# Rotary halves in paired tiles instead of swapped projections, in the last stage of a transformer kernel

**Profile.** The page is one execution under the profiler, slowest core; times in us unless marked ns, Lnnn a source line. Parts: engine busy times, 40 slices in busy tenths (PEclk is TensorE's granted clock), DMA queues, the critical chain, the costliest instruction groups (busy, mean ns, idle before and its releaser), DMA issues. The chain is left out here.

```text
span 678.5 us, 9402 instructions; the slowest of 8 cores (669.3 to 678.5 us)
## 1 busy us (share of the span) xinstructions
PE 556.6 (82%) x3428; PEld 233.5 (34%) x3428; DVE 419.8 (62%) x698; ACT 375.1 (55%) x639; POOL 169.2 (25%) x166
## 2 busy tenths in 40 slices
PE   4756666828798888898999986899988897899986
PEld 2101111315333334343444431122212445644664
DVE  4998998854438862553454458899921566355642
ACT  3999999923333553324522221688865576446624
POOL 4977785400111110000100010010000364036310
PEclk9999996968897999999999995799966999998887
DMA  9400007153943000000850004000000020002000
GB/s 251 152 0 1 1 0 217 32 171 78 297 139 94 1 1 1 0 1 0 305 171 0 0 14 150 1 1 1 1 1 1 1 63 1 1 16 47 2 1 15
DMA packets 12574, 37.90 MB, mean 56 GB/s; under 512 B 1456, under 2 KB 7856, under 8 KB 12016
## 3 DMA queue, kind: packets, MB, share of 16 engines
q1 hardware_dynamic: 11120, 33.11, 15.4%
q10 hardware_dynamic: 640, 2.10, 1.5%
q0 software_dynamic: 768, 2.10, 1.3%
HBM read 27.60 MB, written 7.60 MB: 52 GB/s over the span
## 5 line engine op out<-in xcount | busy, mean ns | idle before, releaser
L1384 POOL TENSOR_TENSOR a_dmg<-a_d_pad 128x1856 f32<-128x1856 f32 (+3 forms) x24 | 91.4, 3833 | 31.1 <-PE PS L1484 22.7
L1114 ACT ACTIVATE a_probs<-PS 128x512 f32<-128x512 f32 x128 | 67.1, 606 | 32.8 <-PE PS L1019 32.2
L1673 DVE SCALAR_TENSOR_TENSOR a_bond<-a_a_pad,a_pos,PS 128x464 f32<-128x464 f32 (+3 forms) x128 | 83.0, 714 | 0.2
L1174 DVE TENSOR_REDUCE a_mx<-PS 128x2 f32<-128x1024 f32 x64 | 74.2, 1218 | 5.0 <-PE PS L1008 4.9
L453 ACT ACTIVATE m_silu<-PS 128x512 f32<-128x512 f32 x43 | 25.5, 597 | 65.8 <-PE PS L392 65.8
L1571 ACT ACTIVATE a_dmg<-a_dmg,w_a 128x1856 f32<-128x1856 f32 (+3 forms) x32 | 61.2, 1913 | 0.2 <-DVE a_dmg L1686 0.2
L537 DVE TENSOR_TENSOR m_prod<-m_silu,PS 128x512 f32<-128x512 f32 x43 | 29.5, 687 | 51.0 <-ACT m_silu L453 35.4
L1564 ACT ACTIVATE a_bond<-a_bond 128x1856 f32<-128x1856 f32 (+3 forms) x32 | 58.3, 1822 | 1.9 <-DVE a_bond L1673 1.9
L1484 PE MATMUL PS<-a_dmg,w_a_later 128*32 128x464 f32 (+3 forms) x256 | 35.1, 621 | 22.7 <-ACT a_dmg L1571 22.5
L1484 PE MATMUL PS<-a_bond,w_a_later 128*32 128x464 f32 (+3 forms) x256 | 35.7, 630 | 19.6 <-ACT a_bond L1564 19.5
L392 PE MATMUL PS<-X,w_m 128*128 128x512 f32 x86 | 45.4, 610 | 1.7 <-ACT m_silu L453 1.7
(11 more groups left out here) (348 smaller groups left out, 967.7 us busy)
## 6 DMA issues: line engine op xcount, KB each, us to landing
w_f<-f_f_dram SPq DMA_DIRECT2D x1, 5453.0 KB, 23.0
w_m<-m_f_dram SPq DMA_DIRECT2D x1, 4640.0 KB, 18.1
scratch<-a_probs SPq DMA_DIRECT2D x8, 512.0 KB, 3.4
w_m<-m_f_dram SPq DMA_DIRECT2D x1, 2692.5 KB, 18.5
a_band<-scratch SPq DMA_DIRECT2D x8, 256.0 KB, 5.8
a_band<-scratch ACTq DMA_DIRECT2D x8, 256.0 KB, 6.6
f_v_even<-f_v POOLq DMA_DIRECT2D x16, 128.0 KB, 2.3
a_q_str<-strip_scratch SPq DMA_DIRECT2D x2, 768.0 KB, 5.0
```

Source lines behind the costliest of these rows:

```text
L1114: act.activation(probs[:, step % RING, j, :], PS[:, 4 + v % 3, :], ACT.Exp).then_inc(exped, 1)
L1174: dve.tensor_reduce(mx[:, g % 2, tt, 2 * pr:2 * pr + 2], PS[:, bank:bank + 2, :], AX, ALU.max, negate=True).then_inc(maxed, 1)
L1384: pool.tensor_tensor(dmg[:, n % RING, :, t0:], later, own, ALU.subtract).then_inc(dmg_in, 1)
L1673: m = dve.scalar_tensor_tensor(bond[:, n % RING, c, t0:], a_pad[:, g, d + t0:d + T], pos[:, d:d + 1], PS[:, OWN_A, t0:], ALU.add, ALU.subt ...
```

**Timings so far.**

| quantity | value |
|---|---|
| median of 3 runs | 681.27 us (680.22, 681.27, 700.22) |
| profiled execution, its own time | 680.29 us |
| its span, slowest core | 678.5 us (all cores 669.3 to 678.5) |
| PE, VectorE, ScalarE, GpSimd busy | 82%, 62%, 55%, 25% of the span |
| PE busy and granted clock, 540 to 545 us | 5.00 us of 5.00, 1.00 |
| PE busy and granted clock, 605 to 615 us | 10.00 us of 10.00, 0.81 |
| step of back-to-back 128x512 VectorE operations, from 534.26 us | 0.66 us (starts 534.26, 534.92, 535.58, 536.24) |
| GpSimd's 128x512 addition (L1959) beside VectorE | 1.57 us |
| GpSimd's DMA issues (L1949, L1950) | 0.53 and 0.52 us |
| w_f load | 5453.0 KB, 23.0 us to landing |

**Computes.**

```python
def l2norm(t):
    return t / jnp.clip(jnp.linalg.norm(t, axis=-1, keepdims=True), 1e-12)
def rotate_half(x):
    x1, x2 = jnp.split(x, 2, axis=-1)
    return jnp.concatenate([-x2, x1], axis=-1)
def rotary_xpos(q, k):
    ...
    q = q * cos * scale + rotate_half(q) * sin * scale
    k = k * cos / scale + rotate_half(k) * sin / scale
    return (q, k)
def _layer(x, wqkv, qs, ksc, wo, lg, lb, w1, b1, w2, b2):
    h = shift_token(x)
    q, k, v = jnp.split(h @ wqkv, 3, axis=-1)
    q, k, v = (to_heads(q), to_heads(k), to_heads(v))
    q = l2norm(q) * qs
    k = l2norm(k) * ksc
    q, k = rotary_xpos(q, k)
    o = local_attention(q, k, v)        # QK_SCALE 8, softmax over 128 keys
    x = x + o @ wo
    h = layernorm(shift_token(x)) * lg + lb
    a, g = jnp.split(h @ w1 + b1, 2, axis=-1)
    return x + (a * gelu(g)) @ w2 + b2
```

**Change tried.** Halves in tiles of their own.

A tile now holds one rotary half (32 channels) of four heads, and a pair of tiles both halves of them, so that the partner of a channel is in the same partition of the other tile. The order is q of heads 0 to 3, k of heads 0 to 3, q of heads 4 to 7, k of heads 4 to 7. The swapped projections go. Each projected tile is multiplied twice, by cosine for its own half and by sine for the other; GpSimd adds a pair in one operation, and one normalisation works on a pair. The squares of a pair are added in one PSUM bank. The result goes to `staged`, and eight DMAs of 32 partitions per pair, issued by SyncE, put it into `q` and `k`, where both halves of a head lie together as before. Scores wait for these DMAs. A single bank holds v. The setting up of scales has twelve small operations instead of eight.

```diff
-    LAYERS, HALVES, TILES = 2, 2 * TT, 8
+    LAYERS, HALVES, PAIRS = 2, 2 * TT, 4
-    SCORES_AT = TILES
+    SCORES_AT = PAIRS
+        straight = s.sb(f"{tag}_straight", [P, 3, 2, T])
+        crossed = s.sb(f"{tag}_crossed", [P, 3, 2, T])
+        staged = s.sb(f"{tag}_staged", [P, PAIRS, 2, T])
+        sq = s.sb(f"{tag}_sq", [P, 2, 2, T])
...
         @block.sync
+            for u in range(LAYERS):
+                for m in range(PAIRS):
+                    sp.wait_ge(qk_ready, at(u, PAIRS, m + 1))
+                    for part in range(2):
+                        for j in range(4):
+                            low = 64 * (j % 2) + 32 * part
+                            tile = 2 * (m // 2) + j // 2
+                            to = k[low:low + 32, tile, 64:64 + T] if m % 2 else q[low:low + 32, tile, :]
+                            sp.dma_start(to, staged[32 * j:32 * j + 32, m, part, :]).then_inc(moved[m], 16)
...
         @block.gpsimd
-                    if tick < TILES:
+                    if tick < PAIRS:
+                        g = u * PAIRS + tick
+                        pool.wait_ge(straight_ready, 2 * (g + 1))
+                        pool.wait_ge(crossed_ready, 2 * (g + 1))
+                        pool.tensor_tensor(straight[:, g % 3, :, :], straight[:, g % 3, :, :], crossed[:, g % 3, :, :],
+                                           ALU.add).then_inc(rotated, 1)
-                    for tt in V_AT.get(tick - 1, ()):
-                        shift_v(u, tt)
+                    if tick < TT:
+                        shift_v(u, tick)
...
         @block.tensor
+                g = u * PAIRS + m
                 if m >= 2:
-                    pe.wait_ge(crossed_ready, g - 1)
-                pe.matmul(PS[:, swap_bank(m), :], W[f"qk_sw{u}"][:, bass.ts(ORDER[m], P)], h[:, :],
-                          start=True, stop=True).then_inc(swapped, 1)
+                    pe.wait_ge(crossed_ready, 2 * (g - 1))
+                    pe.wait_ge(sq_ready, 2 * (g - 1))
+                for part in range(2):
+                    pe.matmul(PS[:, pair_bank(m) + part, :], W[f"qk{u}"][:, bass.ts(2 * m + part, P)], h[:, :],
+                              start=True, stop=True).then_inc(projected, 1)
...
             def norm_sums(u, m):
+                g = u * PAIRS + m
+                if m >= 2:
+                    pe.wait_ge(log_ready, g - 1)
+                for part in range(2):
+                    pe.wait_ge(sq_ready, 2 * g + part + 1)
+                    mm = pe.matmul(PS[:, sums_bank(m), :], W["head_ones"], sq[:, m % 2, part, :],
+                                   start=(part == 0), stop=(part == 1))
+                mm.then_inc(summed, 1)
...
             def scores(u, n):
+                if tt == 0:
+                    pe.wait_ge(moved[2 * side], 128 * (u + 1))
+                    pe.wait_ge(moved[2 * side + 1], 128 * (u + 1))
...
                 for tick in range(TICKS):
-                    if tick < TILES:
+                    if tick < PAIRS:
                         project(u, tick)
-                    for tt in V_AT.get(tick, ()):
-                        make_v(u, tt)
-                    if 0 <= tick - 1 < TILES:
+                    if 0 <= tick - 1 < PAIRS:
                         norm_sums(u, tick - 1)
+                    if tick < TT:
+                        make_v(u, tick)
...
         @block.scalar
             def square(u, m):
+                g = u * PAIRS + m
                 if g >= 2:
                     act.wait_ge(summed, g - 1)
-                act.activation(sq[:, m % 2, :], PS[:, qk_bank(m), :], ACT.Square).then_inc(sq_ready, 1)
+                for part in range(2):
+                    act.wait_ge(crossed_ready, 2 * g + part + 1)
+                    act.activation(sq[:, m % 2, part, :], PS[:, pair_bank(m) + part, :], ACT.Square)\
+                       .then_inc(sq_ready, 1)
...
                 for tick in range(TICKS):
-                    if tick < TILES:
+                    if tick < PAIRS:
                         square(u, tick)
-                    for tt in V_AT.get(tick, ()):
-                        keep_v(u, tt)
-                    if 0 <= tick - 1 < TILES:
+                    if 0 <= tick - 1 < PAIRS:
                         invert_norm(u, tick - 1)
+                    if tick < TT:
+                        keep_v(u, tick)
...
         @block.vector
+            def rotate(u, m, part):
+                g, kind = u * PAIRS + m, m % 2
+                dve.wait_ge(projected, 2 * g + part + 1)
+                if g >= 3:
+                    dve.wait_ge(qk_ready, g - 2)
+                    dve.wait_ge(rotated, g - 2)
+                own = scale[:, u, part, kind:kind + 1]
+                other = scale[:, u, 2 * part, kind:kind + 1]
+                src = PS[:, pair_bank(m) + part, :]
+                dve.scalar_tensor_tensor(straight[:, g % 3, part, :], src, own, W["cos"][:, bass.ts(kind, T)],
+                                         ALU.mult, ALU.mult).then_inc(straight_ready, 1)
+                dve.scalar_tensor_tensor(crossed[:, g % 3, 1 - part, :], src, other, W["sin"][:, bass.ts(kind, T)],
+                                         ALU.mult, ALU.mult).then_inc(crossed_ready, 1)
...
             def normalise(u, m):
-                to = q[:, i, :] if i < 4 else k[:, i - 4, 64:64 + T]
-                dve.scalar_tensor_tensor(to, rnorm[:, m % 2, :], 1e12, straight[:, g % 3, :], ALU.min, ALU.mult)\
+                own = rnorm[:, m % 2, :].rearrange("p (o t) -> p o t", o=1).to_broadcast([P, 2, T])
+                dve.scalar_tensor_tensor(staged[:, m, :, :], own, 1e12, straight[:, g % 3, :, :], ALU.min, ALU.mult)\
                    .then_inc(qk_ready, 1)
...
                 for tick in range(TICKS):
-                    if tick < TILES:
-                        keep_straight(u, tick)
-                        cross(u, tick)
-                    if 0 <= tick - NORM_LAG < TILES:
+                    if 0 <= tick - NORM_LAG < PAIRS:
                         normalise(u, tick - NORM_LAG)
+                    if tick < PAIRS:
+                        rotate(u, tick, 0)
+                        rotate(u, tick, 1)
...
-    f.add("head_ones", np.kron(np.eye(2), np.ones((64, 64))).astype(np.float32))
+    f.add("head_ones", np.kron(np.eye(4), np.ones((32, 32))).astype(np.float32))
```

More of the change, by code:

```diff
@@ L1830, in local_ffn @@
         v_even = s.sb(f"{tag}_v_even", [P, TT, T])
-        straight = s.sb(f"{tag}_straight", [P, 3, T])
-        crossed = s.sb(f"{tag}_crossed", [P, 3, T])
-        sq = s.sb(f"{tag}_sq", [P, 2, T])
+        straight = s.sb(f"{tag}_straight", [P, 3, 2, T])
+        crossed = s.sb(f"{tag}_crossed", [P, 3, 2, T])
+        staged = s.sb(f"{tag}_staged", [P, PAIRS, 2, T])
+        sq = s.sb(f"{tag}_sq", [P, 2, 2, T])
         rnorm = s.sb(f"{tag}_rnorm", [P, 2, T])
-        scale = s.sb(f"{tag}_scale", [P, LAYERS, 4])
+        scale = s.sb(f"{tag}_scale", [P, LAYERS, 3, 2])
         neg_max = s.sb(f"{tag}_neg_max", [P, RING, 4])
@@ L1856, in local_ffn @@
         projected = s.sem(f"{tag}_projected")
-        swapped = s.sem(f"{tag}_swapped")
         sq_ready = s.sem(f"{tag}_sq_ready")
@@ L1865, in local_ffn @@
         qk_ready = s.sem(f"{tag}_qk_ready")
+        moved = [s.sem(f"{tag}_moved{m}") for m in range(PAIRS)]
         v_made = s.sem(f"{tag}_v_made")
@@ L1906, in half, with pair_bank, sums_bank @@
             return n % TT, n // TT
[L1908 to L1914, removed]
+        V_BANK = 6
+        def pair_bank(m):
+            return 0 if m % 2 == 0 else 4
+        def sums_bank(m):
+            return 3 if m % 2 == 0 else 7
         def place(p, use):
@@ L1978, in project @@
                     pe.wait_ge(lower_ready, u + 1)
[L1979 to L1983, removed]
-                if m >= 2:
-                    pe.wait_ge(crossed_ready, g - 1)
-                pe.matmul(PS[:, swap_bank(m), :], W[f"qk_sw{u}"][:, bass.ts(ORDER[m], P)], h[:, :],
-                          start=True, stop=True).then_inc(swapped, 1)
-            def norm_sums(u, m):
-                pe.wait_ge(sq_ready, at(u, TILES, m + 1))
-                pe.matmul(PS[:, qk_bank(m), :], W["head_ones"], sq[:, m % 2, :], start=True, stop=True)\
-                  .then_inc(summed, 1)
+                g = u * PAIRS + m
+                if m >= 2:
+                    pe.wait_ge(crossed_ready, 2 * (g - 1))
[3 more added lines that the diff above has]
+                              start=True, stop=True).then_inc(projected, 1)
+            def norm_sums(u, m):
+                g = u * PAIRS + m
[6 more added lines that the diff above has]
+                mm.then_inc(summed, 1)
             def make_v(u, tt):
-                if tt >= 2:
-                    pe.wait_ge(v_ready, at(u, TT, tt - 1))
-                pe.matmul(PS[:, 6 + tt % 2, :], h[:, bass.ts(tt, P)], W[f"v{u}"], start=True, stop=True)\
+                if tt:
+                    pe.wait_ge(v_ready, at(u, TT, tt))
```

(70 more changed lines are left out.)

2 lines of the change are left out of this document (removed).

**After the run.** The kernel now needs 1.4% more time.

The kernel became slower: 696.09 us median of 5 runs (687.4 to 707.94) against 681.27 us (675.2 to 700.22). The ratio is 1.0144, 95% interval 1.0097 to 1.0192, so about 9.8 us (6.6 to 13.1 on 681.27). The profiled execution took 687.40 us; its slowest core's span is 685.4 us.

The account below looks back on a forecast made before the run. The prediction took TensorE to bound the projections before, and a VectorE-ScalarE loop of 5.9 us a pair after; 680.6 - 2.8 - 8.7 + 1.2 = 670.3, predicted 670.5 us, range 665 to 678.

Parts of the forecast that it names:

- the joining copies: Ahead of the scores: a 128 KB copy lands in 2.3 us, a pair's eight small ones estimated at three to four.
- the sum: Whole kernel: 680.6 less 2.8 (layer 1) and 8.7 (layer 2), plus 1.2 for wider last normalisations, gives 670.3 us.
- The slack: Time left for the copies: four us ahead of pair 1's scores, some eight for pair 3, needed at the fifth half.
- 0.6 was forecast: In each layer's attention: the wider last normalisation stands ahead of the second maximum and gives 0.6 us back.
- The loop: Per pair: four rotary operations, last square, logarithm and exponential, double-width normalisation, then the next rotation; 5.9 us with handovers.
- The mis-sized term: Double-width normalisation on VectorE, 1.35 us per pair; GpSimd's add, twice 1.57 us, and two DMA issues fit under the loop.
- The gain of layer 2: First projection to first exponential in layer 2: 30.9 us before, 22.2 after, so 8.7 us saved.
- a possible gain: TensorE, less busy, might keep its full clock longer at the end, worth up to 4 us.
- The way to the other side: Eight copies on one queue take 8 us or more, scores wait in both layers, clock falls: about 684 us.

**Why the prediction was wrong.**

The forecast was 670.5 us (665 to 678), a gain of some 10 us; the kernel lost 1.4% (ratio 1.0144, interval 1.0097 to 1.0192).

**Main cause: the joining copies stand on the path, where the sum had nothing for them.** The eight copies that join the heads of a pair must land before TensorE can compute scores: pairs 0 and 1 before the first half of the attention, pairs 2 and 3 before the fifth. The forecast held that the eight take three to four microseconds and hide, with four to spare ahead of the first scores and some eight ahead of the fifth half. The stage, from its first projection to the end of the span, took 140.1 us in the median core before and 145.0 after. With the copies left out (the result written straight from the normalisation, heads unjoined) it took 141.5. With them out and two unused f32 matmuls on TensorE for each of three pairs it took 138.1, and the kernel stood level with the one before: 0.9986 (0.9942 to 1.003). Nor is this the clock in disguise: where filler on TensorE kept the granted clock at 1.00 through the whole of layer 1's projection and attention (two cores with bf16 filler, two with f32, all with the copies in) the attention still took 26.8 to 27.2 us, against 24.8 before.

SyncE needs 0.59 us to issue one copy and, in the slowest core, 4.9 to 6.1 us for the eight of a pair, and the last has landed 2.0 us after its own issue began: 558.48 to 564.81 us for pair 1, so 6.3 and not three to four. The price could be had before. In the trace of the kernel before SyncE issues two bursts of six DMAs of 96 to 288 KB, 0.7 to 0.8 us each (timeline, core 5):

```profile
197.98 4.01 SPq L279 DMA_DIRECT2D strip_scratch<-a_parts  x6
...
405.45 4.97 SPq L279 DMA_DIRECT2D strip_scratch<-a_parts  x6
```

A DMA has two durations, and a burst on one queue pays the issue once for every DMA. The Trainium skill, DMA: Bandwidth & Descriptors, section "Anatomy of one DMA — SWDGE (gpsimd) path", puts the fixed cost of one DMA issued from GpSimd at about 2.0 us, most of it the receipt of the write. The landing of SyncE's copies here is near it, 2.0 us from the start of the issue; what the forecast lacked is the queue of issues ahead of the last copy.

**The slack was under six microseconds at both places, and the copies overdraw it.** Without the copies TensorE begins the first scores 5.0 to 6.0 us after pair 1 is normalised, and the fifth half 4.8 to 5.8 us after pair 3 is, not eight. With them it is 6.4 to 6.5 us (8.2 once) and 6.4 to 8.2 us. Pair 3's normalisation waits behind the first half's exponentials, its copies wait for pair 2's on the same queue, and they need another 7: from 570.29 (normalised) to 577.10 us (masks, the first matmuls of the fifth half's scores) in the slowest core, where TensorE stood 1.89 us; ahead of the first scores it stood 0.74. The attention grew from 24.8 to 27.7 us in layer 1 and from 26.2 to 27.6 in layer 2, where 0.6 was forecast.

**The loop was right in kind and 5% short in size.** The forecast said that the eight matmuls taken off TensorE in a layer, 6.9 us at 0.86 each, do not come back as time, since rotation (VectorE), square and inversion (ScalarE) and normalisation (VectorE) follow each other in one circle, 5.9 us a pair. Measured: 6.2 us (rotations of pairs 2 and 3 begin at 552.16 and 558.37), and 7.2 before the first of them, so the rotation of pair 3 began 1.5 to 1.6 us later than forecast in each layer. The mis-sized term is the normalisation, 1.35 us in the sum and 1.77 and once 2.71 in the trace, because it waited for GpSimd's double addition (2.36 us); it takes 1.22 where nothing holds it. The same operation of half width had taken 0.68 us before, as it mostly began ahead of the addition. The Trainium skill, SBUF — State Buffer, section "SBUF: two separate sides", calls the port pair that a VectorE operation with two SBUF inputs shares with GpSimd an exclusive lock, held for the whole instruction; the trace agrees, in that each delayed normalisation ended about 1.1 us after the addition did.

**The gain of layer 2 was counted on a slowed core.** 8.7 us were taken as 30.9 less 22.2. The 30.9 belong to core 5, one of two whose clock stood at 0.81 in most of that layer; the six others took 26.4 us in both layers. For them the same sum gives 4.2 us. With this alone put right, the forecast's sum (which starts at 680.6, between the 680.29 and 681.27 us measured) would have given about 675 and not 670, still a gain.

**The clock was taken as a possible gain and was a cost.** Before, the granted clock stayed at 1.00 in layer 1 in seven of eight cores, and fell for 3.4 us in the other. After, in the slowest core, TensorE was busy 3.13 us of 6 at the end of the loop and then at a mean clock of 0.55 for ten: masks and scores of a half took 0.64 and 1.13 us, not 0.41 and 0.67. With the copies out, the first attention took 25.3 us in the two cores whose clock fell once in it, for 3.4 us, and 27.6 in the six where it fell for 6.8 and again for 3.4 us; the stage took 137.7 and 138.5 us, against 141.4 to 141.7. So the longer falls cost about 2.3 us in that attention. With the copies the clock fell in layer 1 of all eight cores. The loop's idle time has a part in it: with filler, bf16 or f32, ahead of the loop's sums it stayed at 1.00 up to the first exponential in every undisturbed core, with the copies and without. Behind that point neither filler held it in all cores.

**The parts add up in the median core.** For an undisturbed core the forecast's sum gives a stage shorter by 2.8 + 4.2 - 1.2 = 5.8 us, so about 134.4; it took 145.0. Of the 10.6 us between them the copies are 3.5 (145.0 to 141.5, left out), the clock 3.4 (141.5 to 138.1, with the f32 work on TensorE), and the loop and what is behind it 3.7 (138.1 to 134.4). Taken in the other order the copies are more: with the f32 work on TensorE in both kernels, leaving them out takes off 8.8 us, some 7 of them theirs by an estimate. So the share of each depends on the other, and no single figure is the price of the copies.

**The way to the other side was named, and undersold.** It was eight copies taking 8 us or more, both layers waiting for them before the scores, with a falling clock, for 684 us. They took 6.5 from the normalisation, the clock did fall, and the longer wait was before the fifth half; slower by over 2% was given a chance of 0.02, and the range ended at 678.

What stays open: the stage accounts for 4.9 us in the median core, the measured ratio for about 9.8 with an interval that begins at 6.6. The medians of the cores' spans differ by 5.4 us in the profiled executions. The rest lies in which core is last: after, it was one that entered the stage at 539.9 us, where the last to enter before did so at 537.9. No run separates that from chance. What makes the clock fall in some cores and not in others of one kernel stays open too. The half microsecond by which the time from the end of the second attention to the end of the span grew (22.1 us for 21.5) does not lie in the layers: from the end of the last VectorE operation to the end of the span it is 5.4 us after and 4.9 before, and 5.4 in the kernels without copies as well.

**What to carry to other kernels.**

Price a burst of small DMAs by its issues, about 0.6 us here on SyncE for each one ahead of the last, plus one landing of 2.0 us, and look for rows of such a burst before the change; then ask when the last of them is issued, not when the data is made, and set it against the slack at every place that needs the data. When work is taken off the engine that bounds a loop, sum the circle that is left, including its handovers and whoever holds a shared port, and read the stretch in all cores before a duration of the slowest is used. TensorE, relieved of work, got a lower clock here for what it still had to do.

**What the runs showed that was not expected.**

- A DMA issue holds SyncE for 0.59 us and ScalarE for 0.62 us in the median (up to 1.2); four in a row on ScalarE, from 551.54 to 554.71 us, held its squares up by 2 us.
- The waiting goes both ways: a normalisation of 1.22 us took 2.71 us behind GpSimd's addition, and 4.01 us where GpSimd's DMA issues stood ahead of the addition; and an addition of GpSimd that began behind a normalisation took 2.7 to 3.2 us, not 2.36.
- TensorE's clock fell to its lower level (0.50) behind stretches with 0.90 us busy of 3 and 3.13 of 6, and the mean was 0.57 and 0.55 over the next 4 and 10 us, though the engine was busy for 90% and more of them; before, it stayed at 1.00 through a stretch with 9.25 us busy of 12.
- Filler on TensorE isn't free of doubt: with f32 filler and no copies, six cores took 137.5 to 139.1 us for the stage and two took 144.7 and 144.8.
- With the copies left out the first exponential of layer 2 came only 0.2 us earlier, though with them 6.5 us lay between pair 1's normalisation and the scores: without them it was still 6.0, since TensorE had other work until then.
